# First stage of a convolution-attention kernel: unrolled, token values by transposes, image x in two buffers, norm maxima for two chunks at once

## What was changed

The loops over batches become one unrolled loop over 24 chunks. The token values are no longer products of their own: the value image of a chunk, with its bias, is transposed on TensorE in six 128x128 blocks, during the next chunk, and VectorE copies the result once. x gets two buffers, each loaded in three pieces, the next batch but one being loaded once its buffer is free; statistics follow in three pieces over three chunks, and normalisation is dealt out over chunks 3, 4, 5 and 0. The norm products use 32 weight columns and write four 32-partition groups of one two-bank tile, so that one maximum covers two chunks. Token stores are counted apart from the others and come one chunk late. The first loads of attention are issued one by one at chunks 8 to 13. Below stand the new lines and their surroundings; the lines that they replace are those of the function above.

```diff
+        CHUNKS = B * NC
+        PIECES = 3
+        EACH = NC // PIECES
+        GROUP = P // HG
+        MI, MQK = 3 * KT, 2 * KT
+        HI, LO = 0, 1
+        PARTS = ((HI, HI), (HI, LO), (LO, HI))
+        NB_IMG = 3
+        SLOT_STORES = 5 * 16
+        MEAN_AT, VAR_AT = 2, 3
+        NORMALISE_AT = {3: (0, 1), 4: (2, 3), 5: (4,)}
+        LAST = NC - 1
...
+        x_sb = sb("cx", [P, 2, KT, N])
...
         ps_img = [ctx.enter_context(nc.psum_tensor(f"cpi{i}", [P, 512], F32)) for i in range(NB_IMG)]
...
+        ps_tok = ctx.enter_context(nc.psum_tensor("cpt", [P, 2 * 512], F32))
+        ps_norm = ctx.enter_context(nc.psum_tensor("cpn", [P, 2, 512], F32))
...
             def load_x(b):
...
+                for i in range(PIECES):
+                    part = slice(i * EACH * W, (i + 1) * EACH * W)
+                    sp.dma_start(x_sb[:, b % 2, :, part], x[b:b + 1, :, part].rearrange("a (k p) n -> p (a k) n", p=P)
+                                 ).then_inc(x_in[b % 2][i], 16)
+            def store_tokens(n):
+                b, c = n // NC, n % NC
+                sp.wait_ge(tok_out, n + 1)
+                sp.dma_start(v_tok[b:b + 1, columns(c), :].rearrange("a (j p) n -> p (a j) n", p=P),
+                             vt[:, n % 2].rearrange("p (j n) -> p j n", j=SUB)).then_inc(tok_stored[n % 2], 16)
+            def store_chunk(n):
+                b, c, s = n // NC, n % NC, n % 2
+                sp.wait_ge(split_done, n + 1)
+                for dram, part, m in ((qh, hi, 0), (kh, hi, KT), (ql, lo, 0), (kl, lo, KT)):
+                    sp.dma_start(dram[b * KT:(b + 1) * KT, :, columns(c)].rearrange("k p n -> p k n"),
+                                 part[:, s, m:m + KT, :].bitcast(F32)).then_inc(stored[s], 16)
+                sp.wait_ge(img_out, (n + 1) * MI)
+                sp.dma_start(v_img[b * KT:(b + 1) * KT, :, IMG + c * W:IMG + (c + 1) * W].rearrange("k p n -> p k n"),
+                             vi[:, s]).then_inc(stored[s], 16)
             load_x(0)
...
+            for dst, src in ((wq[:], w_qkv.rearrange("(k p) n -> p k n", p=P)), (bq[:], b_qkv[:]), (gm[:], group_mean[:]),
+                             (heads[:], head_sum[:]), (ident[:], eye[:])):
+                sp.dma_start(dst, src).then_inc(consts_in, 16)
+            load_x(1)
             sp.wait_ge(margin_set, 1)
             for edge in (0, IMG + N):
                 sp.dma_start(v_img[:, :, edge:edge + IMG].rearrange("g p n -> p g n"), margin[:]).then_inc(margins_in, 16)
...
+            FIRST = NC + 2
+            for n in range(CHUNKS):
+                b, c = n // NC, n % NC
+                store_chunk(n)
+                if n:
+                    store_tokens(n - 1)
+                if c == 1 and b + 2 < B:
+                    sp.wait_ge(xn_done, (b + 1) * NC)
+                    load_x(b + 2)
+                if n == FIRST:
+                    for counter in stored:
+                        sp.wait_ge(counter, (NC // 2) * SLOT_STORES)
+                    for counter in tok_stored:
+                        sp.wait_ge(counter, (NC // 2) * 16)
+                    load_queries(sp, q_first, (qh, ql), 0, 0, QW, first_in)
+                if FIRST < n <= FIRST + 4:
+                    load_keys(sp, k_first, (kh, kl), 0, (n - FIRST - 1,), first_in)
+                if n == FIRST + 5:
+                    load_values(sp, v_first, v_tok, 0, 0, first_in)
+            store_tokens(CHUNKS - 1)
             sp.wait_ge(first_in, (4 + 4 + 1) * 16)
             sp.wait_ge(margins_in, 2 * 16)
             for s in range(2):
...
+                sp.wait_ge(stored[s], CHUNKS // 2 * SLOT_STORES)
+                sp.wait_ge(tok_stored[s], CHUNKS // 2 * 16)
...
+            st = Steps(dve, dve_step)
+            def statistics(b, pieces):
+                for i in pieces:
+                    dve.wait_ge(x_in[b % 2][i], (b // 2 + 1) * 16)
+                    nc.vector.memset(dev[:], 0.0)
+                    for k in range(KT):
+                        for c in range(i * EACH, (i + 1) * EACH):
+                            last = nc.vector.bn_stats(stats[:, k, c, :], x_sb[:, b % 2, k, columns(c)])
+                    st.then(last)
+                if PIECES - 1 in pieces:
+                    nc.vector.memset(dev[:], 0.0)
+                    for k in range(KT):
+                        last = nc.vector.bn_aggr(mv[:, k, :], stats[:, k].rearrange("p c s -> p (c s)"))
+                    last.then_inc(aggr_done, 1)
...
+            def normalise(b, c):
+                n = b * NC + c
                 dve.wait_ge(rstd_done, b + 1)
...
+                if b:
+                    dve.wait_ge(img_mm, (n - NC + 1) * MI)
+                for k in range(KT):
+                    last = nc.vector.tensor_scalar(xnf[:, k], x_sb[:, b % 2, k, columns(c)], mean[:, k:k + 1], rstd[:, k:k + 1],
+                                                   ALU.subtract, ALU.mult)
+                st.then(last)
+                st.then(nc.vector.tensor_copy(xn[:, HI, :, columns(c)], xnf[:]))
+                nc.vector.tensor_tensor(xn[:, LO, :, columns(c)], xnf[:], xn[:, HI, :, columns(c)].bitcast(F32), ALU.subtract
+                                        ).then_inc(xn_done, 1)
+                dve.wait_ge(xn_done, n + 1)
+            def take_norms(pair):
+                dve.wait_ge(norm_mm, (pair + 1) * 2 * MQK)
+                nc.vector.reduce_max(norms[:, :, pair:pair + 1].rearrange("p m a -> p (m a)"), ps_norm[:, :, 0:W], AX.X
+                                     ).then_inc(norm_done, 1)
+            def take_tokens(n):
+                dve.wait_ge(tok_mm, n + 1)
+                if n >= 2:
+                    dve.wait_ge(tok_stored[n % 2], n // 2 * 16)
+                nc.vector.tensor_copy(vt[:, n % 2], ps_tok[:, 0:SUB * CH]).then_inc(tok_out, 1)
+            def take_high(n):
+                dve.wait_ge(img_out, n * MI + MQK)
+                if n >= 2:
+                    dve.wait_ge(stored[n % 2], n // 2 * SLOT_STORES)
+                nc.vector.tensor_copy(hi[:, n % 2], qkf[:, n % 2]).then_inc(high_done, 1)
+            statistics(0, range(PIECES))
+            dve.wait_ge(consts_in, 5 * 16)
+            st.then(nc.vector.tensor_copy(wq_split[:, HI], wq[:]))
+            nc.vector.tensor_copy(heads16[:], heads[:, 0:P:P // GROUP])
+            nc.vector.tensor_tensor(wq_split[:, LO], wq[:], wq_split[:, HI].bitcast(F32), ALU.subtract).then_inc(weights_done, 1)
+            deviations(0)
+            variances(0)
+            for c in range(LAST):
+                normalise(0, c)
+            for n in range(CHUNKS):
+                b, c = n // NC, n % NC
+                more = b < B - 1
+                if n and n % 2 == 0:
+                    take_norms(n // 2 - 1)
+                if n:
+                    take_tokens(n - 1)
+                if c == 0:
+                    normalise(b, LAST)
+                if more and c < PIECES:
+                    statistics(b + 1, (c,))
+                if more and c == MEAN_AT + 1:
+                    deviations(b + 1)
+                    variances(b + 1)
                 if more:
...
+                    for d in NORMALISE_AT.get(c, ()):
+                        normalise(b + 1, d)
+                take_high(n)
+            take_norms(CHUNKS // 2 - 1)
+            take_tokens(CHUNKS - 1)
+            dve.wait_ge(norm_done, CHUNKS // 2)
+            nc.vector.reduce_max(peaks[:], norms[:].rearrange("p m (b c) -> p m b c", b=B), AX.X).then_inc(peaks_done, 1)
+            dve.wait_ge(peaks_mm, 1)
+            st.then(nc.vector.reduce_max(heads_top[:], ps_st[0:B, 128:384].rearrange("b (m a h) -> b m h a", m=2, a=2), AX.X))
+            st.then(nc.vector.tensor_tensor(bound[:], heads_top[:, 0], heads_top[:, 1], ALU.mult))
+            nc.vector.reduce_max(worst[:], bound[:], AX.X).then_inc(worst_done, 1)
             dve.wait_ge(worst_mm, 1)
...
             deviation(0)
...
+            for n in range(CHUNKS):
+                if n % NC == MEAN_AT + 1 and n // NC < B - 1:
+                    deviation(n // NC + 1)
+                pool.wait_ge(high_done, n + 1)
+                nc.gpsimd.tensor_tensor(lo[:, n % 2], qkf[:, n % 2], hi[:, n % 2].bitcast(F32), ALU.subtract).then_inc(split_done, 1)
...
+            act.wait_ge(consts_in, 5 * 16)
+            for n in range(CHUNKS):
+                s = n % 2
+                for m in range(MI):
+                    act.wait_ge(img_mm, n * MI + m + 1)
+                    src = ps_img[(n * MI + m) % NB_IMG][:, 0:W]
+                    if m == 0 and n >= 2:
+                        act.wait_ge(split_done, n - 1)
+                        act.wait_ge(norm_mm, (n - 1) * MQK)
+                    if m == MQK and n >= 2:
+                        act.wait_ge(stored[s], n // 2 * SLOT_STORES)
+                        act.wait_ge(tok_mm, n - 1)
+                    if m < MQK:
```

(118 more changed lines are left out.)

148 lines of the change are left out of this document (15 added, 133 removed).

## What the kernel has to compute

```python
x = x + _L0_conv_ref(_gn(x), ...)            # x: (4, 256, 48, 48) float32
# inside _L0_conv_ref, on the normalised x:
qk = _conv1x1(x, w_qk, b_qk).reshape(B, h, 2 * d, N)
v4 = _conv1x1(x, w_v, b_v)                   # the "value image"
pe = _dwconv3x3(v4, w_pe, b_pe)
v = v4.reshape(B, h, d, N)                   # used by tokens in attention
q, k = (qk[:, :, :d, :], qk[:, :, d:, :])
attn = jnp.einsum('bhdi,bhdj->bhij', q, k) * SCALE
attn = jax.nn.softmax(attn, axis=-1)
out = jnp.einsum('bhdj,bhij->bhdi', v, attn)
# afterwards: projection, windowed attention over tokens (layer 1), mixture of 8 experts
```

## Where the time went without the edit

| | before |
|---|---|
| median of 3 executions, us | 3117.75 |
| profiled execution, us | 3118.37 |
| its span, us | 3116.3 |
| TensorE busy in the span | 89% |
| VectorE busy | 74% |
| ScalarE busy | 54% |
| GpSimd busy | 16% |
| mean granted TensorE clock | 0.941 |

### Profiler output for the unedited kernel

The page is one execution under the profiler, slowest core; times in us unless marked ns, Lnnn a source line. Parts: engine busy times, 40 slices in busy tenths (PEclk is TensorE's granted clock), DMA queues, the critical chain, the costliest instruction groups (busy, mean ns, idle before and its releaser), DMA issues. The chain is left out here.

```text
span 3116.3 us, 53439 instructions
## 1 busy us (share of the span) xinstructions
PE 2774.0 (89%) x17655; PEld 1723.6 (55%) x17655; DVE 2318.2 (74%) x3202; ACT 1669.0 (54%) x2323; POOL 483.8 (16%) x317
## 2 busy tenths in 40 slices
PE   5885799999999999999999996899992989899973
PEld 5775544444444444444444443676662888888862
DVE  5664589998899988999999995567663666666653
ACT  2442577877778777787777873344430222222212
POOL 1321211110111101111111111013332000000026
PEclk9997899999999999999999998999985999999985
DMA  5667442331423314233142112543312222222226
GB/s 172 219 229 217 143 95 58 70 83 40 94 60 70 83 40 92 61 70 83 40 101 52 40 37 84 182 121 107 97 46 74 67 68 67 68 67 68 67 76 194
DMA packets 179094, 288.54 MB, mean 93 GB/s; under 512 B 19512, under 2 KB 157312, under 8 KB 173696
## 3 DMA queue, kind: packets, MB, share of 16 engines
q1 hardware_dynamic: 171904, 266.15, 31.5%
q0 software_dynamic: 6912, 18.88, 1.9%
HBM read 166.63 MB, written 108.92 MB: 88 GB/s over the span
## 5 line engine op out<-in xcount | busy, mean ns | idle before, releaser
L731 ACT ACTIVATE aprobs<-ass 128x960 f32<-128x960 f32 (+5 forms) x1440 | 1223.3, 957 | 343.3 <-PE ass L773 343.2
L662 DVE TENSOR_TENSOR asums<-asums,aprobs 128x1920 f32<-128x1920 f32 (+1 forms) x400 | 831.5, 2149 | 0.0
L2340 ACT ACTIVATE erelu<-eph,eb 128x480 f32<-128x480 f32 x192 | 127.1, 662 | 524.7 <-PE eph L2425 495.3
L787 PE MATMUL aso<-aprobs,v_first 128*32 128x480 f32 (+1 forms) x2880 | 329.6, 560 | 0.0
L787 PE MATMUL aso<-aprobs,av 128*32 128x480 f32 (+1 forms) x2880 | 328.1, 558 | 0.0
L607 POOL TENSOR_TENSOR ao<-ao,arden 128x480 f32<-128x480 f32 (+1 forms) x40 | 100.9, 2523 | 1345.0 <-DVE arden L698 1345.0
L2438 PE MATMUL epy<-ew,ehid 128*120 128x256 f32 x2304 | 286.9, 287 | 11.9 <-DVE ey L2384 11.9
L2438 PEld LDWEIGHTS epy<-ew,ehid 128*120 128x120 f32 x2304 | 281.5, 188 | 13.5 <-DVE ey L2384 13.4
L2425 PE MATMUL eph<-ext,ew 128*128 128x480 f32 x1152 | 258.4, 384 | 10.3 <-DVE ew L2354 6.2
L773 PE MATMUL ass<-q_first,k_first 128*128 128x480 f32 (+1 forms) x864 | 228.8, 396 | 19.7 <-issue 16.1
L2425 PEld LDWEIGHTS eph<-ext,ew 128*128 128x128 f32 x1152 | 218.4, 191 | 43.6 <-issue 11.0
(11 more groups left out here) (198 smaller groups left out, 3260.8 us busy)
## 6 DMA issues: line engine op xcount, KB each, us to landing
ew_in<-w SPq DMA_DIRECT2D x16, 1024.0 KB, 9.5
slots<-fzeros SPq DMA_DIRECT2D x18, 640.0 KB, 6.7
ex<-slots SPq DMA_DIRECT2D x24, 480.0 KB, 6.0
results<-ey SPq DMA_DIRECT2D x24, 480.0 KB, 4.0
cx<-x SPq DMA_DIRECT2D x4, 2304.0 KB, 9.1
v_tok<-cvt SPq DMA_DIRECT2D x24, 384.0 KB, 2.5
qh<-chi SPq DMA_DIRECT2D x24, 384.0 KB, 2.5
kh<-chi SPq DMA_DIRECT2D x24, 384.0 KB, 3.1
```

The source lines that it names most:

```text
L662: nc.vector.tensor_tensor(sums[:, acc, :, 0:w], first, probs[:, slot:slot + HG, 0:w], ALU.add).then_inc(add_done, 1)
L731: nc.scalar.activation(probs[:, slot:slot + end - t, 0:w], ps_s[:, t % BANKS:t % BANKS + end - t, 0:w], ACT.Exp, scale=SCALE).then_inc(exp ...
L787: last = nc.tensor.matmul(ps_o[h * HD:(h + 1) * HD, 0:w], v_sb[g][:, kt, h * HD:(h + 1) * HD], probs[:, kt % RING * HG + h, 0:w], start=(k ...
L2340: nc.scalar.activation(relu[:, f % 2], ps_h[f % 4][:, 0:RW], ACT.Relu, bias=b1_sb[:, e, f:f + 1]).then_inc(relu_done, 1)
```

## A guess before measuring

The prediction took TensorE to bound ordinary stretches: start 23, 24 chunks of 9.7 us making 233, collisions 10 and tail 12.4 give 278 us against 358.3, 80 us less. 3117.75 - 80 = 3038 us, between 3018 and 3064.

## On the chip

Faster: a run takes 2.8% less time than it did.

The changed kernel takes 3030.48 us (median of four executions, 3029.37 to 3030.94) against 3115.73 us for the kernel before on the same occasion: a ratio of 0.9723, 95% interval 0.9707 to 0.9739. By that ratio it is 86 us less than 3117.75. The profiled execution has a span of 3027.6 us.

The account below looks back on a forecast made before the run.

Parts of the forecast that it names:

- That only the first stage changes: Whole kernel: the change acts only before the first score matmul at 358.3 us; the later 2758 us keep their time.
- The start at 23 us: Start of the first stage: 23 us, as statistics begin on a third of x; before, first projection at 27.5 us.
- The tail of 12.4 us: End of the first stage: last small transpose to first score matmul, 345.9 to 358.3 us before, kept at 12.4 us.
- Six transposes in 1.5 us, against 2.9 us of products: Each chunk on TensorE: six 128-column transposes, estimated at 0.25 us pipelined, replace 18 token products of 0.16 us.
- TensorE bounds the chunk, 9.5 us and 9.7 with gaps: Each first-stage chunk: projections 7.2 us, transposes 1.5 and norms 0.8 on TensorE make 9.5 us, 9.7 with small gaps.
- 233 + 10 = 243 us: First stage between start and tail: 24 chunks of 9.7 us, 233 us, plus 10 us of collisions with attention loads.
- About 10 us where the attention loads meet the stores: Chunks 8 to 13: about 28 us of full DMA on top of the stores should cost some 10 us.
- VectorE should no longer hold TensorE back: First stage: VectorE loses four separate maxima and bias additions, normalising is spread, so TensorE isn't held; no separate size given.
- The forecast put the batch change down to the burst alone: Batch changes before: TensorE starved, busy 7.6 of 15 us against VectorE's 12.2, because all normalising comes in one burst.
- The strongest way to the other side: First stage: loads and stores saturate DMA, chunks stay at 13.5 us, time about 3125 us; slower was given 0.02.

## Looking back

### Why the prediction was right, and where its reasons were wrong

The time was forecast as 3038 us, 80 us less than before, within 3018 to 3064; it came out as 3030.48 us. The main cause of the gain: TensorE no longer stands before banks of PSUM, the memory that takes its results, that VectorE has yet to read. In the trace of the kernel before it stood so for 44.0 us, its largest wait in this stage, and in that of the changed kernel never. That the cause is bank-by-bank work together with bursts of normalising is shown from the changed kernel: with the bursts and the single norm maxima put back together it took 51 us more and TensorE stood 68.2 us before norm banks, while each put back alone cost 13 and 7.5 us. How much of the 86 us this was worth in the kernel before is not shown: that kernel stood 22.4 us at its three changes of batch, the one with both parts put back 55.6 us.

The second source is the loads of attention: moved back ahead of the last batch's stores they cost 16 us; in the kernel before TensorE stood 24.0 us behind them. The earlier start gives 7.3 us. The dropped token products, put back alone, cost 12.5 us, some 5 of them through a later start. Products, loads, bursts and single maxima put back together made 85 us. What a part is worth depends on the others that are there: all were undone from the changed kernel, none was done alone in the kernel before.

- *That only the first stage changes* was right: from the first score matmul to the end 2758.0 us before and 2758.1 after.
- *The start at 23 us* was 2.8 us too late: with statistics taken from thirds of x as they land, the first projection stood at 20.2 us.
- *The tail of 12.4 us* from the last small transpose to the first score matmul, carried over from before, measured 12.3 us (257.2 to 269.5).
- *Six transposes in 1.5 us, against 2.9 us of products*, was mis-sized on both sides: the transposes occupy TensorE for 0.63 us, the products for 2.26. The saving per chunk, 1.6 us, is near the 1.4 forecast. The Trainium skill, TensorE: Matmul & The Clock Gate, Terms, calls TensorE's transpose mode 4x faster for FP32. A block took 0.10 us here, but no run sets it beside a transpose by another path, so no run here shows that factor.
- *TensorE bounds the chunk, 9.5 us and 9.7 with gaps*, was wrong in its reason. A chunk that waits for nothing takes 7.5 us: 36 projections 6.4 (the forecast's 7.2 is a mean that includes stretches at the lower clock), norms 0.4 against 0.8, transposes 0.6 against 1.5. Yet 24 chunks took 231 us from the first projection to the last token transpose (20.2 to 251.3), 9.6 us each. This includes the collisions with the attention loads, which the forecast counted apart: 233 + 10 = 243 us, against 237 measured up to the last small transpose. Chunks that were too dear made up for waits that had no term, and that the two nearly cancel is luck. TensorE waited 31 us within those 231: 17.1 for VectorE's statistics and 14 behind ScalarE. The trace doesn't divide the other 20 us above 24 x 7.5; a mean granted clock of 0.93 in 20 to 251 us is part of them.
- *What paces the changed stage* is then not TensorE's work alone: with 39 us of token products put back on TensorE only 12.5 us showed, while one store of 0.39 MB more in each chunk cost 17 us, and 1.6 us more of VectorE work a chunk cost 13. Stores and VectorE take part.
- *About 10 us where the attention loads meet the stores* came out near: the six chunks with them, by the issue of their first store (111.3 to 175.9 us), took 10.8 us each, the others 8.8, which is 12 us in all. The 5.7 us for which TensorE waited there for late statistics are among them. Moved back together, the loads cost 16 us more than where they now stand.
- *VectorE should no longer hold TensorE back* was given no term and was right in part. The waits before banks went, 44.0 us to none. A new one came: the statistics of the next batch held TensorE for 17.1 us within the chunks, where the kernel before had no such wait. The forecast put the batch change down to the burst alone, which is worth 13 us; it missed that the burst was dear because TensorE, in its fixed order, stood before a product whose bank VectorE had yet to read.
- *The strongest way to the other side*, that DMA saturates and chunks stay at 13.5 us, came about in part: DMA is above 1.00 from 105 to 180 us, but TensorE still works 12.3 to 13.0 of every 15 us up to 165, and 7.4 in the last 15.

VectorE's largest wait after the change is for token stores, 84.8 us. Twice the trace shows it reaching TensorE: VectorE waits 4.98 us for a token store until 103.58 us, and the statistics behind it come so late that TensorE, idle for 5.01 us, goes on at 106.99; at 171.58 us it is 5.70 us. How much a third token slot would give back was not tried.

### What to carry to other kernels

An engine that works in fixed order and needs a bank from another engine at each step inherits every burst of that engine. Spreading the burst or widening the bank can each bring most of the gain alone (undoing one cost 13 or 7.5 us, undoing both 51), so test such parts in pairs before one is called worthless. And price a dropped piece of work by what paces the new schedule: 39 us of TensorE work put back cost about 12.5 us here. Last, a changed kernel with its parts undone is not the kernel before: with all four undone the time was the same (ratio 0.9997), but TensorE stood 44.8 us at the changes of batch instead of 22.4, so compare the waits as well as the times.

### What the hardware showed that was not expected

VectorE's normalising was stretched where it met GpSimd. The timeline of the changed kernel with the bursts and the single norm maxima put back:

```profile
90.51 4.00 DVE L251 TENSOR_SCALAR cxnf<-cx,cmean,crstd 128x384 f32<-128x384 f32 x2
...
90.67 3.62 POOL L331 TENSOR_TENSOR clo<-cqkf,chi 128x1536 fp32r<-128x1536 f32 x1 [17.18 <-DVE chi L274]
...
94.55 0.56 DVE L254 CAST cxn<-cxnf 128x768 fp32r<-128x768 f32 x1
```

Two subtract-and-multiply instructions that take 0.87 us elsewhere take 4.00 us when the second meets GpSimd's 3.62 us subtraction; the next instruction starts just after GpSimd ends at 94.3 us. This happens in all six bursts of that kernel and makes them 18.8 us longer. The Trainium skill, GPSIMD Engine Reference, Key points, says that GpSimd shares its SBUF interfaces with VectorE and that VectorE instructions in a two-port mode or with two SBUF inputs contend with it. The trace agrees that they get in each other's way, in that VectorE loses 3.13 us beside GpSimd's 3.62; in which mode the VectorE instruction ran it does not show. In the changed kernel the longest single one took 2.98 us against a median of 0.476; two pairs were stretched there, by 4.2 us in all, and in the kernel before the pairs lost 3.5 us.

The starved stretches also lose clock. Stretches of the same kernel (busy us and instructions of each engine, clock, DMA share, GB/s):

```profile
75.00:90.00 15.00, 6.58 (x30) 6.17 (x31) 10.82 (x19) 2.50 (x5) 0.00 (x0) 0.59 0.41 144
...
150.00:165.00 15.00, 7.26 (x32) 6.86 (x33) 10.51 (x18) 2.68 (x5) 0.00 (x0) 0.59 1.06 302
```

With TensorE busy 6.6 to 7.3 of 15 us the granted clock is 0.59, near the lower of the two levels (1.2 of 2.4 GHz), and six transposes that took 0.88 us at full clock took 1.48 us at 84 us. In the changed kernel the clock is 0.89 to 1.00 in every stretch of 15 us from 30 to 255 us, but for the one from 165 to 180 us, where TensorE is busy 7.4 of 15 us and the clock is 0.77.
